# Second attention of a two-layer gated block: separate queries and keys, 64-row score pairs, shared work for the softmax

## What was changed

The second attention gets a function of its own. Queries and keys are projected apart (8 products each per batch, two heads to a product), and the scores of two heads are two products over 64 rows each, rows 0 to 63 and rows 64 to 127, into different PSUM banks. The keys and values of the first three batches and all mask rows are made in the first experts phase. GpSimd subtracts the minimum over four heads at once, ScalarE takes one 128x512 exponential, and VectorE sums it; GpSimd still divides. All projections of a batch go through one PSUM bank (`in_ps`) and all transposed probabilities through another (`t_ps`); the scores have four. The heads of a group are now those of one row half.

```diff
+def second_attention_phase(nc, k, w):
...
+        ctxT = [t.sb(f"ctxT{i}", [128, S]) for i in range(2)]
+        xn = [t.sb(f"xn{i}", [128, D]) for i in range(2)]
+        xnT = [t.sb(f"xnT{i}", [128, S]) for i in range(2)]
+        qT = [t.sb(f"qT{i}", [128, NC8, S]) for i in range(2)]
+        kT = [t.sb(f"kT{i}", [128, NC8, S]) for i in range(2)]
+        v = [t.sb(f"v{i}", [128, INNER]) for i in range(2)]
+        oT = [t.sb(f"oT{i}", [128, NC8, S]) for i in range(2)]
+        probs = [t.sb(f"probs{i}", [128, G, S]) for i in range(2 * U)]
+        low = [t.sb(f"low{i}", [128, G]) for i in range(2 * U)]
+        total = [t.sb(f"total{i}", [128, G]) for i in range(2 * U)]
+        inv = [t.sb(f"inv{i}", [128, G]) for i in range(2 * U)]
+        pT = [t.sb(f"pT{i}", [128, G, S]) for i in range(U)]
+        sc_ps = [[t.ps(f"sc_ps{hf}{r}", [128, G, S]) for r in range(2)] for hf in range(2)]
+        t_ps = t.ps("t_ps", [128, G, S])
+        in_ps = t.ps("in_ps", [128, G, S])
+        o_ps = t.ps("o_ps", [128, G, S])
+        y_ps = t.ps("y_ps", [128, G, S])
...
+            def project_k(i, b, q, half):
+                if half == 0:
+                    pe.wait_ge(ctx_in[q], 16 * (i + q - 1))
+                    pe.wait_ge(q_ready, 2 * b) if early(b, EARLY + 2) else pe.wait_ge(v_ready, 2 * (b - 1 - EARLY))
+                else:
+                    pe.wait_ge(q_ready, 2 * b + 1)
+                for c in range(G):
+                    at = 128 * (G * half + c)
+                    mm = nc.tensor.matmul(in_ps[:, c, :], k.wk1[:, at:at + 128], ctxT[q][:, :], start=True, stop=True)
+                mm.then_inc(k_made, 1)
+            def turn_x(b, q):
+                pe.wait_ge(xn_ready, b + 1)
+                pe.wait_ge(q_ready, 2 * b) if early(b, EARLY) else pe.wait_ge(k_ready, 2 * (b - EARLY) + 1)
+                nc.tensor.transpose(in_ps[:, 0, :], xn[q][:, :], k.ident[:, :]).then_inc(xnT_made, 1)
+            def project_q(b, q, half, bank=in_ps):
+                if half == 0:
+                    pe.wait_ge(xnT_ready, b + 1)
+                elif early(b, EARLY):
+                    pe.wait_ge(q_ready, 2 * b + 1)
+                else:
+                    pe.wait_ge(k_ready, 2 * (b - EARLY) + 2)
+                for c in range(G):
+                    at = 128 * (G * half + c)
+                    mm = nc.tensor.matmul(bank[:, c, :], k.wq1[:, at:at + 128], xnT[q][:, :], start=True, stop=True)
+                mm.then_inc(q_made, 1)
+            def project_v(b, q, half):
+                if half:
+                    pe.wait_ge(v_ready, 2 * (b - EARLY) + 1)
+                elif runs(b, 1):
+                    pe.wait_ge(q_ready, 2 * b + 4)
+                else:
+                    pe.wait_ge(v_ready, 2 * (b - EARLY))
+                nc.tensor.matmul(flat(in_ps), ctxT[q][:, :], k.wv1[:, half * 512:half * 512 + 512],
+                                 start=True, stop=True).then_inc(v_made, 1)
+            def scores(b, q, half):
+                pe.wait_ge(q_ready, 2 * b + half + 1)
+                if not early(b, EARLY):
+                    pe.wait_ge(k_ready, 2 * (b - EARLY) + half + 1)
+                if not early(b, 1):
+                    pe.wait_ge(masked, U * (b - 1) + 2 * half + 2)
+                for c in range(G):
+                    for r in range(2):
+                        side = slice(64 * r, 64 * r + 64)
+                        keys = k.k1[side, b, G * half + c, :] if early(b, EARLY) else kT[q][side, G * half + c, :]
+                        mm = nc.tensor.matmul(sc_ps[half][r][:, c, :], qT[q][side, G * half + c, :], keys, start=True, stop=True)
+                mm.then_inc(sc_made, 1)
+            def turn_probs(b, q, g):
+                pe.wait_ge(probs_ready, U * b + g + 1)
+                if early(b, 1) and g == 0:
+                    pe.wait_ge(q_ready, 4)
+                else:
+                    pe.wait_ge(pT_ready, U * b + g)
+                for c in range(G):
+                    mm = nc.tensor.transpose(t_ps[:, c, :], probs[U * q + g][:, c, :], k.ident[:, :])
+                mm.then_inc(pT_made, 1)
+            def values(b, q, half):
+                pe.wait_ge(pT_ready, U * b + 2 * half + 2)
+                if not early(b, EARLY):
+                    pe.wait_ge(v_ready, 2 * (b - EARLY) + 2)
+                if half or not early(b, 1):
+                    pe.wait_ge(o_ready, 2 * b + half)
+                for c in range(G):
+                    for r in range(2):
+                        at = DH * (HALF * half + 2 * c + r)
+                        held = k.v1[:, b, at:at + DH] if early(b, EARLY) else v[q][:, at:at + DH]
+                        mm = nc.tensor.matmul(o_ps[64 * r:64 * r + 64, c, :], held, pT[2 * half + r][:, c, :], start=True, stop=True)
+                mm.then_inc(o_made, 1)
+            def project_out(b, q):
+                pe.wait_ge(o_ready, 2 * b + 2)
+                if not early(b, 1):
+                    pe.wait_ge(x_ready, b)
+                for c in range(NC8):
+                    mm = nc.tensor.matmul(y_ps[:, 0, :], oT[q][:, c, :], k.wo1[:, c, :], start=(c == 0), stop=(c == NC8 - 1))
+                mm.then_inc(y_made, 1)
+            def step(i, par):
+                b, q = 2 * i + par, par
+                before, ahead = runs(b, -1), runs(b, 2)
+                makes_k = ahead and not early(b + 2, EARLY)
+                makes_v = runs(b, 1) and not early(b + 1, EARLY)
+                turn_probs(b, q, 0)
+                if makes_k:
+                    project_k(i + 1, b + 2, q, 0)
+                if before:
+                    values(b - 1, 1 - q, 1)
+                if ahead:
+                    turn_x(b + 2, q)
+                if runs(b, 1):
+                    scores(b + 1, 1 - q, 1)
+                turn_probs(b, q, 1)
+                if ahead:
+                    project_q(b + 2, q, 0)
+                if before:
+                    project_out(b - 1, 1 - q)
+                if makes_k:
+                    project_k(i + 1, b + 2, q, 1)
+                turn_probs(b, q, 2)
+                if ahead:
+                    project_q(b + 2, q, 1)
+                values(b, q, 0)
+                turn_probs(b, q, 3)
+                if makes_v:
+                    project_v(b + 1, 1 - q, 0)
+                if ahead:
+                    scores(b + 2, q, 0)
+                if makes_v:
+                    project_v(b + 1, 1 - q, 1)
...
+            rounds(step, pe)
+            values(B - 1, 1, 1)
+            project_out(B - 1, 1)
+        @block.scalar
+        def _(act):
...
+            def exponentials(b, q, g):
+                act.wait_ge(shifted, U * b + g + 1)
+                p = probs[U * q + g][:, :, :]
+                nc.scalar.activation(p, p, ACT.Exp, scale=-1.0).then_inc(exp_done, 1)
...
+            def step(i, par):
+                b, q = 2 * i + par, par
+                ahead, following = runs(b, 2), runs(b, 1)
+                makes_k = ahead and not early(b + 2, EARLY)
+                makes_v = following and not early(b + 1, EARLY)
+                take_pT(b, 0)
+                if makes_k:
+                    take_k(b + 2, q, 0)
+                if following:
+                    exponentials(b + 1, 1 - q, 0)
+                if ahead:
+                    take_xnT(b + 2, q)
+                take_pT(b, 1)
+                if ahead:
+                    take_q(b + 2, q, 0)
+                if following:
+                    exponentials(b + 1, 1 - q, 1)
+                if makes_k:
+                    take_k(b + 2, q, 1)
+                take_pT(b, 2)
+                if ahead:
+                    take_q(b + 2, q, 1)
+                if following:
+                    exponentials(b + 1, 1 - q, 2)
+                take_pT(b, 3)
+                if makes_v:
+                    take_v(b + 1, 1 - q, 0)
+                if following:
+                    exponentials(b + 1, 1 - q, 3)
+                if makes_v:
+                    take_v(b + 1, 1 - q, 1)
...
+        @block.gpsimd
...
+            def shift(b, q, g):
+                pool.wait_ge(low_ready, U * b + g + 1)
+                p = probs[U * q + g][:, :, :]
+                nc.gpsimd.tensor_tensor(p, p, wide(low[U * q + g][:, :], S), ALU.subtract).then_inc(shifted, 1)
+            def normalize(b, q, g):
+                pool.wait_ge(inv_ready, U * b + g + 1)
+                p = probs[U * q + g][:, :, :]
+                nc.gpsimd.tensor_tensor(p, p, wide(inv[U * q + g][:, :], S), ALU.mult).then_inc(probs_ready, 1)
+            def step(i, par):
+                b, q = 2 * i + par, par
+                for g in range(U):
+                    if runs(b, 1):
+                        shift(b + 1, 1 - q, g)
+                    if g == 0:
+                        normalize(b, q, U - 1)
+                    elif runs(b, 1):
+                        normalize(b + 1, 1 - q, g - 1)
+            for g in range(U):
```

(281 more changed lines are left out.)

5 lines of the change are left out of this document (3 added, 2 removed).

## What the kernel has to compute

```python
# x, ctx_1024: [16, 128, 128]; second attention: 16 heads of 64
def _L1_xattn_ref(q, k, v, Wq, Wk, Wv, Wo, bo, mask):
    qh, kh, vh = split_heads(q @ Wq), split_heads(k @ Wk), split_heads(v @ Wv)
    dots = jnp.einsum('bhid,bhjd->bhij', qh, kh) * SCALE
    dots = jnp.where(mask[:, None, None, :], mask_value, dots)
    dots = jnp.where(causal[None, None, :, :], mask_value, dots)
    attn = jax.nn.softmax(dots, axis=-1)
    out = jnp.einsum('bhij,bhjd->bhid', attn, vh).transpose(0, 2, 1, 3).reshape(b, n, h * d)
    return out @ Wo + bo

x = x + tanh(g_xattn[0]) * _L0_xattn_ref(layernorm(x), ctx_1024, ctx_1024, ...)   # 16 heads of 8
x = x + tanh(g_ffn[0]) * _L0_ffn_ref(layernorm(x), ...)                           # top 2 of 8 experts, one shared
x = x + tanh(g_xattn[1]) * _L1_xattn_ref(layernorm(x), ctx_1024, ctx_1024, ..., mask)
x = x + tanh(g_ffn[1]) * _L1_ffn_ref(layernorm(x), ...)                           # one expert of 8 per token
```

## The kernel as it stood

| what | us |
|---|---|
| median of 3 runs | 707.69 (707.57 to 708.79) |
| profiled execution, its own time | 706.15 |
| its span in the trace | 703.9 |
| busy in the span: PE, PEld, ACT, DVE, POOL | 574.5, 469.2, 401.7, 357.1, 292.3 |
| second attention: first transpose of TensorE starts at | 336.19 |
| busy in 400 to 530 us: exponentials of one head, ACT L521 (x129) | 49.9 |
| the same stretch: minimum, DVE L677 (x33); division, POOL L617 (x33) | 22.6; 34.3 |

### One profiled run, no edit

How to read it: one execution, slowest core, us unless ns; L and a number is a source line. 1 busy time by engine, 2 the same in 40 slices (tenths; PEclk the granted TensorE clock), 3 DMA queues, 4 the chain that set the end, 5 groups by cost and what they waited for, 6 DMA issues and landing times. The chain is left out here.

```text
span 703.9 us, 15891 instructions
## 1 busy us (share of the span) xinstructions
PE 574.5 (82%) x4546; PEld 469.2 (67%) x4547; DVE 357.1 (51%) x941; ACT 401.7 (57%) x1542; POOL 292.3 (42%) x297
## 2 busy tenths in 40 slices
PE   1899999985992699970889999999999995502996
PEld 1466666655680699960878888888888884502995
DVE  4477878773720144424356555566555563440453
ACT  1799999952422234420586777777766773120663
POOL 3666665642377154443542222222222223053344
PEclk9999999996897799995899999999999999555999
DMA  3012221216011222214010101011010500013231
GB/s 90 4 54 60 68 78 54 77 49 181 23 50 53 50 70 68 69 48 119 13 49 6 50 5 49 6 51 48 4 48 4 176 1 7 2 63 116 61 101 41
DMA packets 32363, 38.17 MB, mean 54 GB/s; under 512 B 7105, under 2 KB 24897, under 8 KB 31777
## 3 DMA queue, kind: packets, MB, share of 16 engines
q1 hardware_dynamic: 28544, 29.33, 14.9%
q0 software_dynamic: 3776, 8.31, 3.3%
HBM read 29.32 MB, written 13.92 MB: 61 GB/s over the span
## 5 line engine op out<-in xcount | busy, mean ns | idle before, releaser
L617 POOL TENSOR_TENSOR att_probs<-att_probs,att_inv 128x512 f32<-128x512 f32 x128 | 133.0, 1040 | 221.3 <-DVE att_inv L697 221.3
L521 ACT ACTIVATE att_probs<-att_probs,att_low 128x128 f32<-128x128 f32 x256 | 99.0, 392 | 0.0
L521 ACT ACTIVATE att_probs<-att_sc_ps,att_low 128x128 f32<-128x128 f32 x256 | 90.1, 380 | 1.7 <-DVE att_low L671 1.2
L674 DVE SCALAR_TENSOR_TENSOR att_probs<-att_sc_ps,att_bias 128x512 f32<-128x512 f32 x64 | 44.2, 691 | 80.0 <-PE att_sc_ps L326 73.3
L336 PEld LDWEIGHTS att_t_ps<-kept_ident,att_probs 128*128 128x128 f32 x512 | 60.1, 142 | 33.1 <-issue 23.5
L336 PE MATMUL att_t_ps<-kept_ident,att_probs 128*128 128x128 f32 x512 | 77.7, 274 | 3.2 <-DVE att_pT L692 2.7
L1111 ACT ACTIVATE ffn_xt<-ffn_bank 128x128 f32<-128x128 f32 x62 | 17.2, 278 | 103.4 <-PE ffn_bank L1031 103.4
L1160 POOL DMA_INDIRECT slots<-ffn_rowbuf,ffn_slot x48 | 48.9, 1019 | 55.4 <-ACT ffn_rowbuf L1088 21.2
L1043 PE MATMUL ffn_bank<-ffn_xt,ffn_upw 128*128 128x128 f32 x496 | 70.2, 286 | 1.9 <-ACT ffn_xt L1111 1.5
L322 PE MATMUL att_sc_ps<-att_kT,att_qT 128*128 128x512 f32 x128 | 71.2, 645 | 0.3 <-issue 0.3
L326 PE MATMUL att_sc_ps<-att_ctxT,att_qT 128*128 128x128 f32 x512 | 69.9, 280 | 0.5 <-DVE att_probs L674 0.5
(11 more groups left out here) (164 smaller groups left out, 1013.6 us busy)
## 6 DMA issues: line engine op xcount, KB each, us to landing
kept_wup<-in_up SPq DMA_DIRECT2D x16, 256.0 KB, 3.0
kept_wdn<-in_down SPq DMA_DIRECT2D x16, 256.0 KB, 3.2
ffn_xin<-slots SPq DMA_DIRECT2D x23, 128.5 KB, 2.3
ffn_xin<-slots SPq DMA_DIRECT2D x39, 65.0 KB, 1.9
slots<-in_padding SPq DMA_DIRECT2D x8, 260.0 KB, 3.9
slots<-in_padding SPq DMA_DIRECT2D x8, 257.0 KB, 3.9
att_ctxT<-in_ctxT SPq DMA_DIRECT2D x32, 64.0 KB, 1.8
ffn_z<-outs SPq DMA_DIRECT2D x8, 256.0 KB, 4.7
```

The source lines that it names most:

```text
L521: last = nc.scalar.activation(p[:, hh, :], src[:, hh, :], ACT.Exp, bias=low[U * q + g][:, hh:hh + 1], scale=-1.0, accum_out=total[U * q + ...
L617: nc.gpsimd.tensor_tensor(p, p, wide(inv[U * q + g][:, :], S), ALU.mult).then_inc(probs_ready, 1)
L674: nc.vector.scalar_tensor_tensor(out=p, in0=sc_ps[g % SB][:, :, :], scalar=-scale, in1=rows(bias[q][:, :], G), op0=ALU.mult, op1=ALU.add). ...
```

## Timing with the edit

Run time went up by 0.59%.

The changed kernel takes 711.98 us (median of 8 runs, 710.15 to 714.58), the kernel before 708.12 us (median of 8, 705.99 to 708.96). The ratio is 1.0059, with a 95% interval of 1.0041 to 1.0078: slower by 0.6%.

The account below looks back on a forecast made before the run. TensorE was taken to bound the second attention. About 5 us saved in the first batches and 21 us on scores, against 10 us of projection-bank waits, made about -16 us: 692 us, range 680 to 710.

Parts of the forecast that it names:

- TensorE bounds the second attention: Second attention: TensorE busy without a gap from 400 to 450 us, a batch of about 15.6 us.
- the softmax work moved between engines is off the path: Second attention's softmax: no cost while no engine passes TensorE's period; GpSimd 8.3, VectorE 11.5, ScalarE 8.5 us a batch.
- The pairs of 64-row products overlap: Second attention's scores: half-array pairs may overlap like value products, 3.6 to 2.3 us a batch, 21 us over 16 batches.
- The rival in the forecast: Score pairs: 128-column weights prevent overlap, leaving new bank waits and a deeper softmax chain; about 712 us, slower's chance 0.20.
- The single bank for all projections: Second attention's projections: TensorE waits for ScalarE's 0.59 us copy at two or three places, perhaps 0.6 us a batch, 10 us.
- The sum of -16 us: Whole kernel: savings on first-batch products and scores, less the waits for the projection bank, about -16 us.
- About 5 us gained in the first batches: Second attention's first three batches: keys are ready, so 16 records of 0.11 us less each, about 5 us in all.
- deeper softmax chain: Both ends of the second attention: a longer softmax chain, named only within the 712 us case, without its own size.
- the slow case: Second attention: pairs do not overlap, new bank waits and a deeper softmax chain remain; about 712 us, chance of slower 0.20.

## Afterwards

### Why the prediction was wrong

The forecast was 692 us from 708: faster, by cheaper score products. Measured was 711.98 us against 708.12 us, slower by 0.6%.

**The main cause.** The score products did become cheaper, by about 22 us (1.79 us for 16 records before, 1.09 us after, 32 times), but in 11 of 16 batches TensorE then waited 1.4 us, 15.4 us in all, for the context of the batch two ahead to be loaded into a buffer that the value products had just released. With the context for the keys in buffers of its own (and a second load to fill them), nothing else changed, the kernel took 699.36 us; a batch of the steady stretch took 15.0 us, where it took 16.1 us with the wait and 15.7 us in the kernel before. A second loss lies at the start of the phase: four GpSimd additions that make the base of the residual stood in front of the second batch's first subtraction and so held up the query products by about 4 us. With these additions moved ahead, nothing else changed, the kernel took 705.59 us; with both edits 694.46 us, 13.9 us faster than the kernel before and close to the forecast. The second attention alone, in the profiled executions, took 256.5 us before, 258.9 us after and 241.9 us with both edits.

Step by step:

- *TensorE bounds the second attention, and the softmax work moved between engines is off the path.* Right for the steady stretch; the first batch is told in the last point. With the base additions moved ahead in both, the kernel with the softmax done as before (16 small exponentials a batch on ScalarE, no subtraction on GpSimd, no sum on VectorE) took 705.25 us against 705.59 us, although ScalarE's load rose from 25 to 37 of 50 us. Both had the context wait; with it gone TensorE's repeated waits were for ScalarE's copies alone.
- *The pairs of 64-row products overlap, as the value products with their two column halves do; 1.3 us a batch.* Right: 1.4 us a batch. Without the alternation, four upper products and then four lower ones, 16 records took 1.64 us and the kernel 728.55 us. Whether the halves or the PSUM banks, which alternate with them, decide is not shown. The rival in the forecast, weight loads of 128 columns that do not overlap, gave the right time, 712 us, by the wrong mechanism. The Trainium skill, TensorEngine Tiling (Array Packing), section Key Properties, says that different tiles can load weights and multiply in parallel; the traces agree, with 1.09 us for 16 records that alternate against 1.64 us for the same 16 that do not.
- *The single bank for all projections costs about 0.6 us a batch in waits for ScalarE.* Right in size: 0.3 us before the second half of the queries, and 0.35 us before the keys once the context wait is out of the way. All waits of TensorE for these copies came to 11.4 us then, against some 10 us forecast.
- *The sum of -16 us.* Here it failed. It counted the products and the bank, but put the wait for the context at nothing, without asking when its buffer comes free; that wait measured 15.4 us. In the new order the values of one batch are the last products but a few transposes before the keys two batches on, into the same one of two buffers, so the load's 1.7 us to landing stand between them, with 0.6 us of transposes to cover them. The change itself has both the load's wait for the value products and the order of the steps; the forecast did not read one against the other.
- *About 5 us gained in the first batches, whose keys are ready, with a "deeper softmax chain" named only as part of the slow case.* This failed as well. The stretch from the first transpose took about 32 us in both profiled executions, though TensorE had 163 records in it and not 223: it waited 3.6, 2.8 and 4.1 us there and its mean granted clock fell to 0.71, from 0.89 before. Windows, kernel before and then kernel after:

```profile
336.19:368.50 32.31, 28.92 (x223) 26.42 (x223) 16.02 (x35) 23.38 (x85) 15.19 (x16) 0.89 0.10 30
```

```profile
336.46:368.33 31.87, 21.20 (x163) 18.08 (x164) 15.93 (x31) 11.65 (x21) 21.16 (x21) 0.71 0.12 43
```

  The first probabilities reached TensorE 14.3 us after the first transpose before and 13.7 us after, so the first softmax takes about as long; 107 records stood ahead of them before and 82 after, and what was taken away came back as the wait of 3.6 us. After the idle stretches the products ran at half speed, at a granted clock of 0.50, the lower of its two levels: 2.08 us for 8 records that later take 1.06 us.

```profile
361.29 2.08 PE L903 MATMUL att_in_ps<-att_xnT,kept_wq 128*128 128x128 f32 x8 [4.11 <-ACT att_xnT L1019]
...
373.49 1.06 PE L903 MATMUL att_in_ps<-att_xnT,kept_wq 128*128 128x128 f32 x8
```

What stays open: the tiles of the second experts, which the change does not touch, took 60.7 us in the profiled execution after and 57.7 us in the one before, at a granted clock of 0.89 and 0.94, since the clock rose a few tiles later. That is 3.0 of the 5.4 us by which these two executions differ. With one or both edits, or with the old softmax, the tiles took 58.9 to 59.9 us, and with the score products not alternating 61.3 us. One execution of each was profiled, and two executions of the kernel before differ by as much and more, with spans of 703.7 us at a mean granted clock of 0.914 and 709.7 us at 0.901. So whether the change has a part in it is not shown; it was not tried. No run took away the waits of 3.6 and 2.8 us at the start either.

### What to carry to other kernels

When products are put in a new order, take each buffer that is loaded again and measure from its last reader to its first next reader; if that is less than the load's time to landing (0.6 us of transposes against 1.7 us here), the saved matrix time comes back as a wait. Two buffers more were worth 12.6 us here. Products that are taken out of a stretch in which the engine waits anyway save nothing. Work that is done once, put into an engine's queue between two batches, delays all that waits for that engine in order, even on other engines; put it where the engine has nothing to do yet. And products on half the rows were cheap here only when they alternated between the halves, and with them between the PSUM banks: 1.09 against 1.64 us for 16 records.

### What was not expected of the hardware

One small VectorE operation was slower beside GpSimd: the normalisation of a batch's rows (128x128, SBUF to SBUF) took 664 ns on average from 400 to 530 us in the kernel after, 318 ns in the run with the softmax of before, while the reductions stayed at 686 ns. The mean hides two kinds, which take turns. Timeline of VectorE and GpSimd in the kernel after, one of each:

```profile
427.70 1.04 POOL L1103 TENSOR_TENSOR att_probs<-att_probs,att_low 128x512 f32<-128x512 f32 x1 [2.00 <-DVE att_low L1147]
428.50 0.35 DVE L1134 TENSOR_SCALAR att_xn<-kept_x,kept_mean,kept_rstd 128x128 f32 x1
```

```profile
444.68 1.04 POOL L1108 TENSOR_TENSOR att_probs<-att_probs,att_inv 128x512 f32<-128x512 f32 x1
444.88 0.92 DVE L1134 TENSOR_SCALAR att_xn<-kept_x,kept_mean,kept_rstd 128x128 f32 x1 [0.48 <-issue]
```

The second began at 444.88 us and ended at 445.80, 0.08 us behind the GpSimd product that had begun before it; the first ended 0.11 us behind its own. All 14 normalisations from 340 us on in this trace began while a GpSimd product ran and ended 0.07 to 0.11 us behind it, so they took 0.34 to 1.12 us by how much of that product was left. In the run with the old softmax all 14 began with GpSimd idle and took 0.32 us. So it is not GpSimd's load that counts but whether one of its products is under way when the normalisation begins. The Trainium skill, GPSIMD Engine Reference, section 1. Specifications, says that GpSimd's SBUF interfaces are shared with VectorE and that they contend with VectorE instructions in a mode that uses both ports or with two SBUF inputs; these rows fit that, but the mode of the instruction is not shown by the trace. It cost next to nothing at the end here, since VectorE is not what TensorE waits for in the steady stretch.
